# Gathers of two graph stages issued in short bursts, with a wait for landing between bursts

## The chip, the cores and the metric

The kernel runs on one core of a Trainium2 chip. The metric is the device time of one execution in microseconds (us). Three timed executions of the kernel before gave 1164.7, 1166.24 and 1171.68 us; their median, 1166.24 us, is the time before.

## The reference

The input is `x` (3125 nodes, 256 features) with 50000 edges `src`, `dst`; `dst` is drawn so that low node numbers are frequent and high ones rare. Four layers follow each other, each adding its result to `x` after a layer norm and a ReLU. What matters here:

```python
h = relu(layernorm(x))                      # layer 0: hypergraph convolution, twice
m   = segment_sum(xt[src], dst) * Binv      # mean by destination ("mean")
out = segment_sum(m[dst], src) * Dinv       # mean by source, back ("scatter")
...
h = relu(layernorm(x))                      # layer 1: recurrent (GRU) stage
red = segment_sum(h[src] + relvectors[rel], dst)
x = x + gru_cell(red, h, w_ih, w_hh, b_ih, b_hh)
...                                         # layer 2: graph convolution; layer 3: attention
```

Layer 0 has two such convolutions, so there is a second mean and a second scatter. The changed gathers belong to the second mean and to the segment sum of the recurrent stage.

## The kernel before

The 3125 nodes are 25 tiles of 125. A first part builds a matrix of edge counts (`adj`) in on-chip memory, one 8-bit count per pair of nodes. A segment sum is then a chain of matmuls of TensorE: for each destination tile 25 matmuls, one per source tile, over features kept in `pairA` or `pairB` as high and low halves of 16 bits (512 columns).

For the last tiles, which few edges reach, another way is used. For tiles 14 to 24 ("far" tiles) the sources of their edges are listed in `far_src`, 128 per list, 9 to 12 lists per tile. One **gather** is one indirect DMA issued by GpSimd (POOL), which fetches the 128 rows of one list (1 KB each) from the tensor `pairs` in the chip's memory into a slot; TensorE multiplies it with a one-hot matrix (`hots`). The second mean does so for tiles 18 to 24 (68 gathers, numbered 0 to 67, 10 or 9 per tile), the recurrent stage for tiles 14 to 23 (104 gathers). Slots are few: 24, fewer as the mean goes on, and 28 in the recurrent stage, so that a gather may have to wait for TensorE to be done with an older one (semaphore `F["used"]`).

The order of the tiles is written out. The second mean (`MEAN_ORDER`) computes six near tiles, then far tile 18, then two near tiles and one far tile in turn, and ends with far tile 24. `mean2` (L1065, matmuls L1072) does near tiles, `far_mean2` (L1077, matmuls L1085) far ones; it waits until all gathers of its tile have landed. The recurrent stage (`GRU_ORDER`) works through pairs of tiles; `far_sums` (L1088, matmuls L1100) adds the far ones, `gru` (helper L593) near ones, `turn_hold` (L1161) and `cell` (L1163 to L1183, matmuls L1175 to L1181) do the dense part. `cell` needs a copy that ScalarE makes of the turned state (`turned_out`, L1414, copy L1421). Between the mean and the recurrent stage is the second scatter (`back2`, helper L635). The first scatter, `back1`, uses the same helper.

Each engine has its own instruction stream and executes it in order. POOL's part, `gpsimd` (L941), is: after the first scatter's work it waits until `pairs` is stored (L981), issues all 68 gathers of the second mean one after another (L982, 983), computes the deviations of the second scatter, and then the recurrent stage begins (L987). There, tile by tile, it issues the gathers of `GRU_PACE` (20 at the first tile, 5 at each later one until none is left) and then one `deviation` (L944: small operations at L947, L950, L953). A deviation waits for a variance from VectorE; ScalarE's normalisation (L1439) waits for it, and ScalarE's later work, L1421 among it, is queued behind.

`gather` (L966) waits for a free slot and issues at L969. `rest` (L972) makes POOL wait until the gather given to it has landed. Before the change it is called only among the first 20 gathers of the recurrent stage, ahead of every fifth. ScalarE and SyncE issue the other transfers of these stages on their own queues (saved matrix rows, moved means, old states); none of them goes through POOL's queue.

Of the kernel before, what the change touches and what calls it, by code (L numbers as in the profile page):

```python
# [112 lines left out]
def list_of(tile):  # L113

    at = sum(LISTS[:tile - FAR])
    return range(at, at + LISTS[tile - FAR])
# [120 lines left out]
BURST = 5  # L237
# [34 lines left out]
def wait_past(eng, sem, value):  # L272

    if not (isinstance(value, int) and value <= 0):
        eng.wait_ge(sem, value)
# [341 lines left out]
def main(k, built):  # L617
# [53 lines left out]
    def gathered(n):  # L671

        return rings[next(v.stage for v in VISITS if v.start <= n < v.stop)][HOME[n][0]]

    def landed(q):

        return far_in[q % len(far_in)], 16 * sum(v.stop - v.start for v in VISITS[q % len(far_in):q + 1:len(far_in)])
# [263 lines left out]
    def gpsimd(pool):  # L941
        g = nc.gpsimd

        def deviation(i, st, S, var, rstd, nmr=None, scale=None):  # L944
            per = 1 if scale is None else 2
            pool.wait_ge(S[var], i + 1)
            g.tensor_tensor(st[:, 9:10], st[:, 8:9], k.mhalf[:, 0:1], ALU.pow).then_inc(S[rstd], 1)  # L947
            if scale is not None:
                pool.wait_ge(S[rstd], 2 * i + 1)
                g.tensor_tensor(st[:, 9:10], st[:, 9:10], scale, ALU.mult).then_inc(S[rstd], 1)  # L950
            if nmr is not None:
                pool.wait_ge(S[rstd], per * (i + 1))
                g.tensor_tensor(st[:, 10:11], st[:, 7:8], st[:, 9:10], ALU.mult).then_inc(S[nmr], 1)  # L953
# [5 lines left out]
        def gathers(stage):  # L959

            for q, visit in enumerate(VISITS):
                if visit.stage == stage:
                    for n, s in zip(range(visit.start, visit.stop), list_of(visit.tile)):
                        yield q, n, s

        def gather(q, n, s):  # L966

            wait_past(pool, F["used"], max(HOME[n][1] + 1, VISITS[q - 3].stop if q >= 3 else 0))
            g.indirect_dma_start(gathered(n), None, d["pairs"], bass.IndirectOffsetOnAxis(ap=k.far_src[:, s:s + 1], axis=0)  # L969
                                 ).then_inc(landed(q)[0], 16)  # L970

        def rest(q, n, s):  # L972

            sem, value = landed(q)
            pool.wait_ge(sem, value - 16 * (VISITS[q].stop - n - 1))
# [3 lines left out]
            pool.wait_ge(rowed[i % 4], 16 * (i // 4 + 1))  # L979
            g.tensor_copy(slots[64:128, i % 4, PAIRS - 1, 0:P, 0], slots[0:64, i % 4, PAIRS - 1, 0:P, 1]).then_inc(LATE["joined"][0], 1)  # L980
        pool.wait_ge(M["stored"], 32 * TILES)  # L981
        for one in gathers(0):  # L982
            gather(*one)
        for i in range(TILES):
            deviation(i, k.st[i % 2], B, "var", "rstd", "nmr")

# [2 lines left out]
        waiting = gathers(1)  # L989
        for i in range(TILES):  # L990
            for m, one in enumerate(itertools.islice(waiting, GRU_PACE[i])):
                if m and m % BURST == 0:
                    rest(*before)
                gather(*one)
                before = one
            deviation(i, k.st[i % 2], G, "var", "rstd", "nmr", k.dinvu[:, GRU_ORDER[i]:GRU_ORDER[i] + 1])
# [586 lines left out]
    def vector(dve):  # L1583
# [386 lines left out]
        dve.wait_ge(*after("flagged", 1))  # L1970

    return Stage(sync, gpsimd, vector, scalar, tensor)


# [1707 lines left out]
```

## Time and profile before

| | |
|---|---|
| median of 3 executions | 1166.24 us |
| profiled execution, its own time | 1167.58 us |
| span of the profile | 1164.0 us |
| mean granted clock of TensorE | 0.988 |
| gathers at L969 | 172 |

The span runs from the first to the last recorded instruction; the profiled execution's own time is 3.58 us longer. The page is one execution of the program. Its first part gives the busy time of each engine, its fourth the chain of work that ended last. Timelines list instructions of an engine in order of time; "x22" means that 22 neighbouring ones are merged, and a bracket gives the idle time before the row and what ended it. "issue" stands there when the engine waited for nothing that the profile shows. PEclk is the clock that TensorE was granted, as a share of 2.4 GHz. The time of a DMA row on POOL is that of issuing, not that of the transfer.

### The profile page before, as it was taken

Reading aid. Unit: us, or ns where it says so; the run is one execution under the profiler, and the core shown is the slowest. Engines: PE = TensorE matmul, PEld = TensorE weight load, DVE = VectorE, ACT = ScalarE, POOL = GpSimd, SP = SyncE. Lnnn points to the kernel's source line nnn. Section 1 sums busy time; section 2 is a strip of 40 time slices with the busy share of each in tenths; the row PEclk is TensorE's granted clock in tenths of the full one; section 3 lists DMA queues with packets and bytes.
Section 4 is the critical chain, followed back from the end, with each engine's and each line's share of the span. In section 5 each row is a group of like instructions: output and inputs, shape, how many; then the busy total and the mean of one; then the engine's idle time right before and its main releaser. Section 6 shows DMA issues by size and latency. Waiting matters only on the chain.

```text
span 1164.0 us, 22253 instructions
## 1 busy us (share of the span) xinstructions
PE 1095.2 (94%) x8583; PEld 844.8 (73%) x8583; DVE 698.3 (60%) x2225; ACT 400.8 (34%) x881; POOL 347.0 (30%) x502
## 2 busy tenths in 40 slices
PE   0899999989998997999999999999999999999997
PEld 0466656668887873666888888766676777888985
DVE  7998878964454654622354553254455564876875
ACT  3766665437664610222122121131222221212224
POOL 7421120111000006545011111665575311254310
PEclk9999999999999998999999999999999999999998
DMA  5210010035797723344555543333343231122103
GB/s 187 82 48 20 19 27 20 15 72 170 182 209 171 168 71 113 115 124 119 168 163 187 173 148 115 99 114 99 102 133 103 78 106 56 38 65 69 38 11 114
DMA packets 114283, 119.59 MB, mean 103 GB/s; under 512 B 55032, under 2 KB 92803, under 8 KB 114158
## 3 DMA queue, kind: packets, MB, share of 16 engines
q1 hardware_dynamic: 94876, 77.60, 24.5%
q0 software_dynamic: 12032, 27.45, 8.5%
q10 hardware_dynamic: 7262, 13.04, 3.3%
q8 instruction: 70, 1.15, 0.4%
q14 instruction: 43, 0.35, 0.1%
HBM read 65.33 MB, written 35.50 MB: 87 GB/s over the span
## 4 chain that ended last, share of the span: by engine, by line
PE 79%; DVE 12%; issue 3%; POOL 2%; DMA 1%; ACT 1%; SPq 0%; DVEq 0%; ACTq 0%; POOLq 0%
PE ps L635 21%; PE ps L593 16%; PE ps L1072 9%; PE ps L2457 8%; PE ps L1041 4%; PE ps L1175 3%; PE ps L1177 3%; PE ps L2499 2%; PE ps L1100 2%; PE ps L1202 2%; PE ps L1181 2%; PE ps L1179 2%; PE ps L1085 1%; PE ps L1271 1%; DMA adj<-in_dst_rows,adj 1%
## 5 line engine op out<-in xcount | busy, mean ns | idle before, releaser
L635 PE MATMUL ps<-big,pairB 128*128 128x250 fp8e4 (+1 forms) x2600 | 281.4, 269 | 7.1 <-issue 5.1
L635 PEld LDWEIGHTS ps<-big,pairB 128*128 128x128 f16 x2600 | 247.4, 98 | 40.2 <-issue 7.1
L2457 PE MATMUL ps<-pairA,adj 125*125 125x512 f16 x625 | 188.9, 385 | 0.2 <-ACT adj L2386 0.2
L947 POOL TENSOR_TENSOR st<-st,mhalf 125x1 f32<-125x1 f32 x76 | 49.1, 646 | 324.5 <-DVE st L1742 324.2
L593 PE MATMUL ps<-adj,pairB 125*128 125x250 fp8e4 (+1 forms) x1600 | 140.7, 248 | 1.2 <-DVE pairB L1804 1.2
L593 PEld LDWEIGHTS ps<-adj,pairB 125*128 125x128 f16 x1600 | 127.4, 98 | 14.3 <-DVE pairB L1804 1.5
L2386 ACT ACTIVATE adj<-ps 125x450 fp8e4<-125x450 f32 (+6 forms) x191 | 98.2, 520 | 78.4 <-PE ps L2499 65.5
L1072 PE MATMUL ps<-pairA,adj 125*125 125x512 f16 x450 | 103.8, 388 | 7.8 <-issue 7.5
L2457 PEld LDWEIGHTS ps<-pairA,adj 125*125 125x125 fp8e4 x625 | 79.0, 139 | 38.3 <-issue 2.0
L1072 PEld LDWEIGHTS ps<-pairA,adj 125*125 125x125 fp8e4 x450 | 62.6, 140 | 47.5 <-issue 13.6
L593 PE MATMUL ps<-adj,pairA 125*128 125x250 fp8e4 (+1 forms) x800 | 84.3, 264 | 1.8 <-issue 1.5
L593 PEld LDWEIGHTS ps<-adj,pairA 125*128 125x128 f16 x800 | 73.7, 98 | 10.4 <-issue 2.8
L969 POOL DMA_INDIRECT pairB<-t_pairs,far_src x70 | 68.7, 981 | 26.7 <-issue 17.7
L1353 ACT ACTIVATE whh<-adj 125x1625 fp8e4<-125x1625 fp8e4 (+1 forms) x50 | 75.1, 1501 | 0.9
L2130 POOL TENSOR_TENSOR xin<-work,xin 125x256 f16<-125x256 f32 x25 | 21.2, 848 | 169.7 <-ACT xin L2411 169.7
L1771 DVE TENSOR_TENSOR big<-ps,gates_b 125x512 f32<-125x512 f32 x25 | 17.2, 686 | 64.3 <-PE ps L1181 64.3
L1041 PE MATMUL ps<-W,work 128*125 128x256 f32 x200 | 51.9, 382 | 1.9 <-ACT work L1365 1.9
L1724 DVE SCALAR_TENSOR_TENSOR work<-ps,rsB,work 125x256 f32<-125x256 f32 x25 | 12.0, 481 | 61.7 <-ACT work L1388 50.7
L980 POOL COPY big<-big 64x125 fp8e4<-64x125 fp8e4 x25 | 8.3, 338 | 136.5 <-DMA big<-adj 136.5
L1175 PE MATMUL ps<-whh,W 128*125 128x512 f32 x100 | 47.1, 593 | 0.0
L1177 PE MATMUL ps<-wih,work 128*125 128x512 f32 x100 | 47.0, 592 | 0.0
L1598 DVE SCALAR_TENSOR_TENSOR work<-ps,rsD,b 125x256 f32<-125x256 f32 x25 | 12.1, 484 | 56.5 <-PE ps L1041 56.4
(374 smaller groups left out, 1863.5 us busy)
## 6 DMA issues: line engine op xcount, KB each, us to landing
t_adjTp<-big SPq DMA_DIRECT2D x25, 416.0 KB, 3.9
big<-t_adjTp ACTq DMA_DIRECT2D x25, 416.0 KB
pairB<-xin SPq DMA_DIRECT2D x100, 64.0 KB, 2.0
t_pairs<-pairA SPq DMA_DIRECT2D x50, 112.0 KB
t_xh<-work SPq DMA_DIRECT2D x13, 256.0 KB
pairB<-in_x SPq DMA_DIRECT2D x5, 640.0 KB, 9.9
t_h0p<-pairB SPq DMA_DIRECT2D x5, 640.0 KB
work<-t_xh SPq DMA_DIRECT2D x25, 128.0 KB
```

Of the source, the lines that this page charges most:

```text
L593: last = pe.matmul(out, src[:, j, FEAT * part + 128 * c:FEAT * part + 128 * (c + 1)], rhs(j, tiles), start=(n + part == 0 and not begun), ...
L635: last = pe.matmul(out, half_pair(k, m, b)[:, FEAT * part + 128 * c:FEAT * part + 128 * (c + 1)], slots[:, s:s + n, m, 0:P, b], start=star ...
L947: g.tensor_tensor(st[:, 9:10], st[:, 8:9], k.mhalf[:, 0:1], ALU.pow).then_inc(S[rstd], 1)
L969: g.indirect_dma_start(gathered(n), None, d["pairs"], bass.IndirectOffsetOnAxis(ap=k.far_src[:, s:s + 1], axis=0)).then_inc(landed(q)[0], 16)
L1041: last = pe.matmul(k.ps[0:P, 6 + i % 2, 0:FEAT], stationary(i // 2 % 2, i, c), w[:, c, :], start=(c == 0), stop=(c == KC - 1))
L1072: last = pe.matmul(k.ps[0:P, t % 4, :], k.adj[:, j, PITCH * i:PITCH * i + P], k.pairA[:, j, :], start=(j == 0), stop=(j == TILES - 1))
L1100: last = pe.matmul(k.ps[0:128, bank, at:at + P], x[:, FEAT * part + 128 * c:FEAT * part + 128 * (c + 1)], hots[s], start=False, stop=True, ...
L1175: pe.matmul(gate, hT[p % 2][:, i % 2, c, :], k.whh[:, c, 0:2 * FEAT], start=(c == 0), stop=False)
L1177: pe.matmul(gate, stationary(p % 2, i, c), k.wih[:, c, 0:2 * FEAT], start=False, stop=(c == KC - 1))
L1353: s.activation(junk[:, 0:(j1 - j0) * P].rearrange("p (j c) -> p j c", c=P), cols[:, i, j0:j1, 0:P], ACT.Copy, saturate=False, accum_out=(k ...
L2386: s.activation(k.adj[:, :, PITCH * i + blk.at:PITCH * i + blk.at + blk.width], k.ps[0:P, BANK[n], 0:blk.width * TILES] .rearrange("p (n j) ...
L2457: last = pe.matmul(k.ps[0:P, 6 + t % 2, :], k.adj[:, j, PITCH * i:PITCH * i + P], k.pairA[:, j, :], start=(j == 0), stop=(j == TILES - 1))
```

## The change

POOL waits for a landing ahead of every sixth gather of the second mean (11 waits: ahead of gathers 6, 12, ..., 66), and in the recurrent stage also ahead of the first gather of every tile but the first (17 more waits, beside the three that there were). The wait is for the gather issued last. Nothing else is changed: the gathers, their slots and their order stay.

```diff
@@ -979,8 +979,11 @@
             g.tensor_copy(slots[64:128, i % 4, PAIRS - 1, 0:P, 0], slots[0:64, i % 4, PAIRS - 1, 0:P, 1]).then_inc(LATE["joined"][0], 1)
         pool.wait_ge(M["stored"], 32 * TILES)
-        for one in gathers(0):
+        for m, one in enumerate(gathers(0)):
+            if m and m % 6 == 0:
+                rest(*before)
             gather(*one)
+            before = one
         for i in range(TILES):
             deviation(i, k.st[i % 2], B, "var", "rstd", "nmr")
 
@@ -989,7 +992,7 @@
         waiting = gathers(1)
         for i in range(TILES):
             for m, one in enumerate(itertools.islice(waiting, GRU_PACE[i])):
-                if m and m % BURST == 0:
+                if (i or m) and m % BURST == 0:
                     rest(*before)
                 gather(*one)
                 before = one
```

## Rows read from the trace of the kernel before

**Rows 1.** The page, part 1: TensorE over the whole span, busy us (share) and instructions.
```profile
PE 1095.2 (94%) x8583; PEld 844.8 (73%) x8583; DVE 698.3 (60%) x2225; ACT 400.8 (34%) x881; POOL 347.0 (30%) x502
```

**Rows 2.** The page, part 4: the chain that ended last, by engine.
```profile
PE 79%; DVE 12%; issue 3%; POOL 2%; DMA 1%; ACT 1%; SPq 0%; DVEq 0%; ACTq 0%; POOLq 0%
```

**Rows 3.** TensorE's waits, whole span: line <- cause: total us, times, longest.
```profile
PE ps L1072 <- issue: 7.5, 6, 2.1
...
PE ps L1100 <- issue: 2.5, 3, 1.2
```

**Rows 4.** Timeline of POOL, second mean: start us, us, instruction, [idle before <- cause].
```profile
434.17 1.05 POOL L969 DMA_INDIRECT whh<-t_pairs,far_src  x1 [26.27 <-DMA t_pairs<-pairA]
...
461.80 0.95 POOL L969 DMA_INDIRECT pairB<-t_pairs,far_src  x1 [0.30 <-issue]
470.63 0.95 POOL L969 DMA_INDIRECT whh<-t_pairs,far_src  x1 [7.87 <-PE ps L1085]
```

**Rows 5.** Timeline of TensorE, second mean: neighbouring instructions merged, xcount.
```profile
429.15 23.34 PE L1072 MATMUL ps<-pairA,adj 125*125 125x512 f16 x106
453.59 1.10 PE L1072 MATMUL ps<-pairA,adj 125*125 125x512 f16 x4 [1.09 <-issue]
...
464.18 5.96 PE L1072 MATMUL ps<-pairA,adj 125*125 125x512 f16 x13 [0.82 <-issue]
469.97 1.03 PE L1085 MATMUL ps<-whh,adj 128*125 128x512 f16 x4
...
535.21 0.60 PE L1085 MATMUL ps<-pairB,adj 128*125 128x512 f16 x2
...
548.13 0.62 PE L1085 MATMUL ps<-W,adj 128*125 128x512 f16 x2
...
550.10 10.16 PE L635 MATMUL ps<-big,pairB 128*128 128x250 fp8e4 x93
```

**Rows 6.** Windows: length, PE, PEld, DVE, ACT, POOL busy, PEclk, DMA, GB/s.
```profile
446.00:452.00 6.00, 5.86 (x28) 3.64 (x27) 1.29 (x7) 0.00 (x0) 4.48 (x6) 1.00 0.40 113
...
458.00:464.00 6.00, 2.28 (x4) 0.54 (x3) 0.00 (x0) 0.00 (x0) 3.81 (x4) 0.50 0.40 111
```

**Rows 7.** Windows from 423 to 550 us, their sum over all thirteen.
```profile
sum 127.00, PE 118.83 PEld 73.11 DVE 52.51 ACT 22.11 POOL 67.96; mean PE 9.14 PEld 5.62 DVE 4.04 ACT 1.70 POOL 5.23
```

**Rows 8.** DMA queues from 452 to 464.2 us: packets, MB, share.
```profile
q0 software_dynamic: 477, 1.30, 38.0%
```

**Rows 9.** Timeline of POOL, recurrent stage.
```profile
732.46 0.94 POOL L969 DMA_INDIRECT big<-t_pairs,far_src  x1 [2.00 <-DMA far_rows<-t_pairs,far_src]
...
740.43 0.94 POOL L969 DMA_INDIRECT pairB<-t_pairs,far_src  x1 [2.04 <-DMA pairB<-t_pairs,far_src]
...
749.10 1.15 POOL L969 DMA_INDIRECT pairB<-t_pairs,far_src  x1 [2.73 <-DMA pairB<-t_pairs,far_src]
...
773.17 0.95 POOL L969 DMA_INDIRECT big<-t_pairs,far_src  x1 [0.32 <-remote]
...
775.42 1.02 POOL L969 DMA_INDIRECT big<-t_pairs,far_src  x1 [0.15 <-issue]
```

**Rows 10.** Timeline of TensorE, recurrent stage, two cycles of four tiles.
```profile
790.08 0.33 PE L1100 MATMUL ps<-adj,big 128*128 128x125 fp8e4 x3 [1.17 <-issue]
...
795.95 1.88 PE L1175 MATMUL ps<-whh,W 128*125 128x512 f32 x4
...
830.43 4.78 PE L593 MATMUL ps<-adj,pairA 125*128 125x250 fp8e4 x43 [1.04 <-issue]
835.04 1.88 PE L1175 MATMUL ps<-whh,W 128*125 128x512 f32 x4
```

**Rows 11.** Timeline of ScalarE, the same two cycles.
```profile
791.62 0.56 ACT L1421 COPY W<-ps 128x500 f32<-128x500 f32 x1
...
831.93 0.55 ACT L1421 COPY W<-ps 128x500 f32<-128x500 f32 x1
```

**Rows 12.** Timeline of TensorE, beginning of the first scatter stage.
```profile
263.30 11.62 PE L635 MATMUL ps<-big,pairB 128*128 128x250 fp8e4 x90 [1.87 <-DMA pairB<-xin]
```

## The prediction

> **What bounds the kernel now.** I read the page's totals first: TensorE is busy 94% of the 1164.0 us span, POOL, which issues every gather, 30% [rows 1]. The chain that ended last says the same: 79% of it is TensorE, 2% POOL, 1% DMA [rows 2]. So a wait added on POOL costs only where TensorE then waits for a gather or for something POOL does later, and the change gains only where it gives TensorE time back. Next the table of TensorE's waits: the first matmuls of the second mean (L1072) lost 7.5 us in 6 waits to "issue", the far sums of the recurrent stage (L1100) 2.5 us in 3 [rows 3]. "issue" means that no engine or DMA seen by the profile was late.
>
> The timelines show when. The 68 gathers of the second mean start at 434.17 us, and the first 22 follow each other without a pause, the last starting at 461.80; then POOL waits until 470.63 for a slot [rows 4]. TensorE runs 106 matmuls in 23.34 us, 0.220 each, up to 452.49; the remaining 22 (the first four and last thirteen are shown) end at 469.97, the last thirteen beginning at 464.18 and taking 5.96 us, over twice as long each [rows 5]. The windows give the reason for that second part: from 458 to 464 the granted clock is 0.50 against 1.00 before, so 1.2 instead of 2.4 GHz, and 4 matmul records stand where 28 stood [rows 6]. At full rate the 22 take 4.84 us and end at 457.33: this place costs 469.97 - 457.33 = **12.64 us**.
>
> The stall begins some 15 gathers into the unbroken train and ends just after its last gather. Between 452 and 464.2 us the gathers' queue (q0) holds 38% of the DMA engines [rows 8]; the same view lists but one other queue, SyncE's, and none for instructions. In the recurrent stage the first twenty gathers already go in fives with waits; later fives have only a deviation between them, and there TensorE's gaps stand: 1.17 us before 790.08, 1.04 before 830.43, and the rest of the three L1100 waits [rows 3, 10]. They sum to 2.5 + 1.04 = 3.54 us. I take both stalls to come from long trains.
>
> The Trainium skill speaks against one reading of this. In "Runtime: NRT & Kernel Launch", section "Instruction fetch mechanics", the next block of instructions is fetched while the current one executes, and the cost of a block boundary is mostly hidden. By that, gathers should not starve TensorE of instructions and shorter trains would return nothing; the trace neither shows a fetch in that window nor another cause.
>
> **What the change adds.** No transfer is added or removed. The second mean gets a wait before gathers 6, 12, ..., 66, so 11; the recurrent stage one before each later group, 17. Each waits for the landing of the gather just issued. Queued behind it on POOL are the next gathers, then the deviations that ScalarE needs.
>
> *Price of one wait.* The nearest rows are the waits that exist: POOL idles 2.00, 2.04 and 2.73 us at them instead of 0.30 between free gathers [rows 4, 9], so 1.70 to 2.43 each, 1.96 in the mean. I take 1.85, nearer the two alike. Zero as a lower bound is excluded, as the data must still arrive after POOL has finished.
>
> The skill would make it less: "DMA: Bandwidth & Descriptors", section "Anatomy of one DMA", has 2.0 us plus bytes at 436 GB/s, an estimate of 2.3 us from issue to landing for 128 KB; that would be 1.05 us per wait beyond the normal step, and the second mean would return all its 12.6 us. The rows (0.95 us of issue plus 1.70) decide against it.
>
> *Second mean, POOL's side.* All POOL work there is the 68 gathers, 67.96 us [rows 7], so 1.00 + 0.30 of gap = 1.30 per gather. Gather n then starts at 434.17 + 1.30 n + 1.85 per wait before it and lands 0.95 + 1.70 = 2.65 later. TensorE needs the far tiles' gathers as wholes: 0-9, 10-19, ..., 40-49, 50-58, 59-67. Far tiles are now visited from 469.97 to 535.21 in five steps of 13.05, the last one 12.92 later [rows 5]. Without the stall the first visit is at 457.33.
> - Gathers 9, 19, 29 land at 450.4, 467.1, 481.9; needed at 457.3, 470.4, 483.4: in time.
> - Gather 39 starts at 495.97 and lands at 498.6, needed at 496.5: 2.1 late.
> - Gather 49 lands at 515.3, needed at 498.6 + 13.05 = 511.7: 3.6 late.
> - Gather 58 lands at 528.9, needed at 528.4: 0.5 late.
> - Gather 67 starts at 434.17 + 87.1 + 20.35 = 541.6, lands at 544.3, needed at 541.8: 2.5 late.
>
> So **POOL becomes what the stage waits for**: ten gathers with their waits take about 16 us, TensorE 13 per visit. The last visit takes 1.97 us (548.13 to 550.10), so the scatter begins at 546.2 instead of 550.10: -3.9, not -12.64. What is late is the landing. A pause of that kind can also cost clock. After the 1.87 us wait at 263.30, 90 matmuls took 11.62 us [rows 12], while 93 of the same kind took 10.16 [rows 5], or 9.83 for 90: 1.8 us more. The last wait (2.5) is of that size, so I charge 1.8 once; clock lost at earlier visits falls into waits that POOL sets anyway. Second mean: **-2.1 us**.
>
> *Recurrent stage.* Now POOL pauses 1.30 us between fives, the deviation inside (774.12 to 775.42); with the wait it is 2.00 [rows 9]: +0.70 each. Of a cycle of four tiles, one five starts after a long wait for VectorE and its wait is free; two more stand ahead of the deviation on which ScalarE's turning copy hangs, so +1.40. That copy ends at 792.18 and 832.48 [rows 11], TensorE uses it at 795.95 and 835.04 [rows 10]: cover of 3.77 and 2.56. If the stalls go, TensorE arrives 1.17 and 1.04 earlier, which leaves 2.60 and 1.52, still above 1.40. So the waits are hidden, the second by 0.1 only, and the stage gains **-3.5 us**.
>
> *Sum.* -2.1 - 3.5 = -5.6. The profiled execution has 1167.58 us (span 1164.0), so 1162.0; the median shown, 1166.24, is 1.34 lower, so **1160.6**.
>
> **The rivals.**
> 1. *Forecast: trains broken, POOL late in the mean.* Its cheap end is 1.70 per wait with every gather at 0.95 + 0.30 [rows 4]: gather 67 starts at 536.6, the scatter at 541.2 without clock loss, -8.9, total -12.4, 1153.8; its dear end is rival 4. For: POOL has to add 20 us in a stage where TensorE has only 13 to give back. Chance 0.60.
> 2. *Full return.* The waits cost half of what I take, TensorE never waits: -12.6 - 3.5 = -16.1, 1150. For: the size of the stall; against: the three measured waits. It decides below 1.1 us per wait. Chance 0.15. The estimate from the skill's DMA page is this case.
> 3. *The change does not do what it says.* Stalls come from something else and stay. The last 16 gathers still cannot start before the visit at 535.21 - 12.95 = 522.3 has freed a slot; from 522.9 on 15 steps of 1.30 and 3 waits of 1.85 bring gather 67 to 548.0, landed 550.6, needed at 548.13: +2.5, with clock +4.3; the recurrent waits stay under their cover. 1168.7 to 1170.5. For: no fetch is seen in the stall. Against: it ends with the train. Chance 0.13.
> 4. *Slower: landings are slow.* The place is POOL's wait, the price 2.43. Gather 67 starts at 548.0, lands 551.4, scatter 553.3: +3.2, +1.8 of clock. In the recurrent stage +1.43 twice per cycle is 2.86, above the covers 2.60 and 1.52 by 0.3 and 1.3; over four cycles some 3 us, leaving -0.5. Together +4.5: 1170.7. It decides from about 2.2 us per wait (11 more waits of 0.35 eat the 3.9). For: one of three waits has it. Chance 0.12.
>
> **The numbers.** Within 1% is what a measurement of this kernel tells from no change (before ran from 1164.7 to 1171.68), so 1154.6 to 1177.9. Faster than that: rival 2 and a bit of 1, 0.17. Slower: no case reaches it by its own sum; 0.07 for the clock staying low over several waits, as it did once from 458 on. The rest, 0.76. The range takes in 1, 3 and 4 and cuts most of 2: 1152 to 1171.
>
> **What would show it.** In the changed trace: TensorE's "issue" waits on L1072 fall under 1 us and the granted clock stays 1.00 from 446 to 470 (else rival 3); POOL idle about 2.15 us before every sixth gather, never for a slot; TensorE waits for DMA at L1085 three or four times, 1 to 4 us each (none: rival 2); the scatter starts near 546; L1100 waits on issue gone, none on ScalarE before L1175. The forecast is wrong above all if a wait costs under 1.3 us or TensorE still stalls.

## The result, and the profile after

The kernel became slightly slower. The kernel after took 1170.2 us (median of 20 executions, 1165.25 to 1173.53), the kernel before 1166.18 us (20 executions, 1163.33 to 1171.68). The ratio is 1.0035, with a 95% interval of 1.0022 to 1.0048: about 4 us lost where 5.6 were forecast as a gain. The result lies inside the forecast's range, 9.6 us above its time.

The profiled execution of the kernel after took 1167.45 us with a span of 1164.0, as long as that of before, but 2.75 us under its own kernel's median. The two traces therefore cannot show the whole difference, only how it is put together.

Page of the kernel after, part 1 (as [rows 1]):

```profile
PE 1093.1 (94%) x8583; PEld 843.9 (73%) x8583; DVE 698.2 (60%) x2225; ACT 400.7 (34%) x881; POOL 345.7 (30%) x502
```

Kernel after, TensorE's waits over the whole span: line <- cause, total us, times, longest. The lines of the helper and of the stages stand three further down than before: L1075 answers to L1072, L1088 to L1085, L1103 to L1100.

```profile
PE ps L635 <- issue: 6.1, 6, 3.4
PE ps L1088 <- issue: 5.5, 2, 2.8
PE ps L593 <- issue: 4.3, 10, 1.0
...
PE ps L1088 <- DVE work L1727: 1.8, 1, 1.8
...
PE ps L1164 <- DMA work<-t_xh: 1.0, 1, 1.0
```

The 7.5 us of the near matmuls and the 2.5 us of L1100 [rows 3] are gone. In their place stand waits of the far matmuls (L1088), 4.3 us of "issue" at L593 (1.5 before), and one wait for a state that SyncE loads. At L1088 the releaser names mislead: TensorE is there waiting for its tile's gathers, whatever the row says ("issue", or VectorE's L1727). The three visits start 2.89, 2.82 and 4.03 us after their last gather (495.46, 513.17 and 541.29), that is, as it lands. The last packets of the third, late one end at 544.89.

**Second mean.** TensorE's timeline (as [rows 5]):

```profile
428.98 27.79 PE L1075 MATMUL ps<-pairA,adj 125*125 125x512 f16 x128
456.60 1.03 PE L1088 MATMUL ps<-whh,adj 128*125 128x512 f16 x4
...
498.35 0.40 PE L1088 MATMUL ps<-W,adj 128*125 128x512 f16 x1 [2.72 <-issue]
...
515.99 1.31 PE L1088 MATMUL ps<-whh,adj 128*125 128x512 f16 x4 [2.82 <-issue]
...
545.32 0.62 PE L1088 MATMUL ps<-W,adj 128*125 128x512 f16 x2 [1.77 <-DVE work L1727]
...
547.28 14.57 PE L635 MATMUL ps<-big,pairB 128*128 128x250 fp8e4 x134
```

All 128 near matmuls now run as one row of 27.79 us, and the first far tile is reached at 456.60 instead of 469.97. Three of the following visits then wait. From the first near matmul to the scatter it is 547.28 - 428.98 = 118.30 us; before it was 550.10 - 429.15 = 120.95 [rows 5]. Of the 12.64 us that the stall had cost, 2.65 came back.

GpSimd's timeline (as [rows 4]):

```profile
433.98 1.05 POOL L969 DMA_INDIRECT whh<-t_pairs,far_src  x1 [26.87 <-DMA t_pairs<-pairA]
...
444.08 0.95 POOL L969 DMA_INDIRECT work<-t_pairs,far_src  x1 [2.22 <-DMA work<-t_pairs,far_src]
...
502.60 0.95 POOL L969 DMA_INDIRECT whh<-t_pairs,far_src  x1 [3.68 <-DMA whh<-t_pairs,far_src]
...
541.29 0.95 POOL L969 DMA_INDIRECT work<-t_pairs,far_src  x1 [0.30 <-issue]
```

Eleven waits, 2.00 to 2.29 us but for one of 3.68; the last gather starts at 541.29 (forecast: 541.6). The long one lies beside a matrix row of 416 KB that ScalarE issues at 496.70.

Windows of the same kernel: length, PE, PEld, DVE, ACT, POOL busy, PEclk, DMA share, GB/s (as [rows 6]):

```profile
446.00:452.00 6.00, 6.00 (x29) 3.84 (x28) 3.94 (x18) 0.89 (x2) 4.16 (x5) 1.00 0.49 144
458.00:464.00 6.00, 6.00 (x30) 3.79 (x29) 5.24 (x24) 1.14 (x3) 3.32 (x4) 1.00 0.41 124
...
500.00:505.00 5.00, 5.00 (x17) 2.84 (x16) 0.91 (x2) 0.89 (x2) 1.91 (x2) 0.70 0.24 72
515.00:520.00 5.00, 4.01 (x11) 2.30 (x12) 0.11 (x1) 0.10 (x1) 3.23 (x4) 0.66 0.68 215
```

From 458 to 464 the granted clock is 1.00 (2.4 GHz) where it was 0.50 (1.2 GHz). It now falls in part of two later windows, each time right after TensorE had waited 2.7 to 2.8 us. After the last wait, of 1.77, it does not: the first 134 matmuls of the scatter take 14.57 us, as long as before.

**Recurrent stage.** TensorE's timeline (as [rows 10]):

```profile
790.39 3.39 PE L593 MATMUL ps<-adj,pairA 125*128 125x250 fp8e4 x30 [0.45 <-issue]
...
823.95 0.43 PE L1164 MATMUL ps<-ident,work 125*128 125x125 f32 x2 [0.97 <-DMA work<-t_xh]
...
906.01 0.38 PE L593 MATMUL ps<-adj,pairA 125*128 125x250 fp8e4 x2 [0.68 <-issue]
907.43 3.28 PE L593 MATMUL ps<-adj,pairA 125*128 125x250 fp8e4 x29 [1.05 <-issue]
```

The stall is still there, in smaller pieces, and one stands where none was: from 896.23 to 915.20 the kernel before took 18.97 us between the ends of two tile pairs, the kernel after 21.02 (893.82 to 914.84). GpSimd in the stage:

```profile
779.26 0.94 POOL L969 DMA_INDIRECT pairB<-t_pairs,far_src  x1 [0.30 <-issue]
...
783.27 1.03 POOL L969 DMA_INDIRECT pairB<-t_pairs,far_src  x1 [1.92 <-DMA pairB<-t_pairs,far_src]
...
788.45 0.95 POOL L969 DMA_INDIRECT pairB<-t_pairs,far_src  x1 [0.30 <-issue]
...
791.80 1.17 POOL L969 DMA_INDIRECT pairB<-t_pairs,far_src  x1 [1.26 <-DMA pairB<-t_pairs,far_src]
```

From the end of a gather to the next five it is 783.27 - 780.20 = 3.07 and 791.80 - 789.40 = 2.40 us, where 2.00 was forecast.

### The profile page after: what moved, and what is told of

Same layout as the page of the kernel before. It is cut to its first block, busy times and chain, and to the rows that moved or that the text cites. A ratio compares the mean times of both kernels' runs of the same rounds, so it can differ in the third digit from the quotient of the medians.

```text
span 1164.0 us, 22278 instructions
## 1 busy us (share of the span) xinstructions
PE 1093.1 (94%) x8583; PEld 843.9 (73%) x8583; DVE 698.2 (60%) x2225; ACT 400.7 (34%) x881; POOL 345.7 (30%) x502
## 3 DMA queue, kind: packets, MB, share of 16 engines
q8 instruction: 70, 1.15, 0.4%
## 4 chain that ended last, share of the span: by engine, by line
PE 78%; DVE 13%; issue 3%; POOL 2%; ACT 2%; DMA 1%; SPq 0%; DVEq 0%; ACTq 0%; POOLq 0%
PE ps L635 21%; PE ps L593 16%; PE ps L1075 8%; PE ps L2460 8%; PE ps L1044 4%; PE ps L1178 3%; PE ps L1180 3%; PE ps L2502 2%; PE ps L1205 2%; PE ps L1103 2%; PE ps L1088 2%; PE ps L1184 1%; PE ps L1182 1%; PE ps L1274 1%; DMA adj<-in_dst_rows,adj 1%
## 5 line engine op out<-in xcount | busy, mean ns | idle before, releaser
L2460 PE MATMUL ps<-pairA,adj 125*125 125x512 f16 x625 | 188.5, 384 | 0.2 <-ACT adj L2389 0.2
L593 PE MATMUL ps<-adj,pairB 125*128 125x250 fp8e4 (+1 forms) x1600 | 140.7, 248 | 1.2 <-DVE pairB L1807 1.2
L593 PEld LDWEIGHTS ps<-adj,pairB 125*128 125x128 f16 x1600 | 127.4, 98 | 14.3 <-DVE pairB L1807 1.5
L1075 PE MATMUL ps<-pairA,adj 125*125 125x512 f16 x450 | 99.4, 381 | 0.0
L593 PE MATMUL ps<-adj,pairA 125*128 125x250 fp8e4 (+1 forms) x800 | 86.2, 264 | 4.6 <-issue 4.3
L1075 PEld LDWEIGHTS ps<-pairA,adj 125*125 125x125 fp8e4 x450 | 62.2, 138 | 36.3 <-issue 1.6
L593 PEld LDWEIGHTS ps<-adj,pairA 125*128 125x128 f16 x800 | 73.5, 98 | 15.4 <-issue 8.0
L1727 DVE SCALAR_TENSOR_TENSOR work<-ps,rsB,work 125x256 f32<-125x256 f32 x25 | 12.1, 482 | 58.8 <-ACT work L1391 50.2
```

The lines of the kernel that those rows point to most:

```text
L593: last = pe.matmul(out, src[:, j, FEAT * part + 128 * c:FEAT * part + 128 * (c + 1)], rhs(j, tiles), start=(n + part == 0 and not begun), ...
L1075: last = pe.matmul(k.ps[0:P, t % 4, :], k.adj[:, j, PITCH * i:PITCH * i + P], k.pairA[:, j, :], start=(j == 0), stop=(j == TILES - 1))
L2460: last = pe.matmul(k.ps[0:P, 6 + t % 2, :], k.adj[:, j, PITCH * i:PITCH * i + P], k.pairA[:, j, :], start=(j == 0), stop=(j == TILES - 1))
```

## The experiments

Two lengths are read from each trace. "Mean" is from the first near matmul of the second mean to the first of its scatter. "Recurrent" is from the last matmul group of the first recurrent tile (L1181; L1184 where lines are shifted) to that of the last tile. Their bounds for before are 429.15, 550.10 and 740.40, 954.47. A dash means that the part is as before.

| kernel | mean, us | recurrent, us | before, median us | ratio (95% interval) |
|---|---|---|---|---|
| before | 120.95 | 214.07 | 1166.18 | |
| after | 118.30 | 216.51 | 1166.18 | 1.0035 (1.0022 to 1.0048) |
| e1 sixes, mean alone | 119.61 | - | 1167.01 | 1.0001 (0.9984 to 1.0017) |
| e2 fives, recurrent alone | - | 218.23 | 1167.01 | 1.0036 (1.0018 to 1.0054) |
| e3 twelves, mean | 112.78 | - | 1167.01 | 0.9937 (0.9914 to 0.9959) |
| e4 sixes by a short operation | 117.64 | - | 1167.01 | 0.9970 (0.9954 to 0.9987) |
| e5 tens, mean | 118.23 | 223.74 | 1177.62 | 0.9957 (0.9937 to 0.9978) |
| e6 eights, mean | 113.90 | 222.57 | 1177.62 | 0.9919 (0.9899 to 0.9939) |
| e7 recurrent, one wait in four | - | 226.05 | 1177.62 | 1.0017 (1.0000 to 1.0034) |
| e8 mean, plain transfers | 107.07 | - | 1177.62 | 0.9871 (0.9847 to 0.9895) |
| e9 recurrent, short operation | - | 215.42 | 1166.43 | 1.0016 (1.0000 to 1.0031) |
| e10 recurrent, plain | - | 208.00 | 1166.43 | 0.9946 (0.9930 to 0.9961) |
| e11 recurrent, plain, waits | - | 208.01 | 1166.43 | 0.9949 (0.9926 to 0.9972) |
| e12 eights by a short operation | 112.02 | - | 1166.43 | 0.9931 (0.9906 to 0.9955) |
| e13 mean, plain, paced | 107.07 | - | 1164.34 | 0.9910 (0.9885 to 0.9936) |
| e14 recurrent, wait inside the five | - | 216.07 | 1177.97 | 0.9931 (0.9907 to 0.9955) |
| e15 waits inside and at the edge | - | 227.53 | 1177.97 | 1.0054 (1.0028 to 1.0079) |
| e16 e12 and e14 together | 112.03 | 214.74 | 1166.02 | 0.9933 (0.9915 to 0.9952) |
| e17 e14 again | - | 212.01 | 1166.02 | 1.0003 (0.9988 to 1.0019) |
| e18 before, unchanged | 119.96 | 214.67 | 1166.02 | 1.0004 (0.9982 to 1.0026) |

On two chips (that of e5 to e8, and that of e14 and e15) the kernel before took 1178 us; on the others 1164 to 1167. The recurrent stage, unchanged in e5 and e6, is 223 us long there against 214: that chip stalls more in this stage. Ratios are each against the kernel before on the same chip.

A length is that of one execution. Where the mean is as before (ten traces, on chips near 1166 and at 1178 alike) it takes 119.58 to 121.67 us; the recurrent stage as before takes 212.98 to 214.92 in six traces on chips near 1166, with 3.4 to 4.4 us of waits on "issue" listed in it. A difference inside these bounds says nothing by itself.

### The two halves apart: e1 and e2

```diff
-        for one in gathers(0):          (e1: this part of the change alone)
+        for m, one in enumerate(gathers(0)):
+            if m and m % 6 == 0:
+                rest(*before)
...
-                if m and m % BURST == 0:  (e2: this part alone)
+                if (i or m) and m % BURST == 0:
```

> Only the 11 waits of the second mean; the recurrent stage as before. Theory A (the loss of the whole change sits in the recurrent stage): this half gains, as the trace of the changed kernel has the scatter 2.8 us earlier: 1162 to 1164 us, ratio 0.996 to 0.998. Theory B (the late landings and the clock that falls with them cost more in most executions than in the profiled one, the recurrent stage is neutral): 1169 to 1171, ratio 1.003 to 1.004.

> Only the 17 waits of the recurrent stage; the second mean as before, with its stall. Theory A: slower by what the first half gives plus the measured 4 us: 1171 to 1174, ratio 1.004 to 1.007. Theory B: 1165 to 1167, ratio 0.999 to 1.001. In the trace, stalls of TensorE on issue in L593 or L1103 of 3 to 5 us say that the waits there do not break them; under 1 us say that they do.

The mean's part gives nothing either way, where each theory had expected a shift (1162 to 1164, or 1169 to 1171): e1 took 1166.53 us, and its stage of 119.61 us lies among those of kernels with an unchanged mean. The recurrent part costs 0.0036 x 1167 = 4.2 us (2.1 to 6.3). Together that is the whole result, 4.1. TensorE's waits in e1, 423 to 550 us:

```profile
PE ps L1088 <- issue: 8.8, 2, 6.2
PE ps L1088 <- DVE work L1727: 1.6, 1, 1.6
```

The stall of the near matmuls is gone and waits for late gathers have taken its place, 10.4 us of them (7.3 in the kernel after, with the same code: one wait was 6.2 us here). TensorE's waits in e2, 728 to 950 us:

```profile
PE ps L593 <- issue: 5.8, 8, 1.0
PE ps L1161 <- DMA work<-t_xh: 1.3, 1, 1.3
```

The stalls of the kernel before (4.0 us listed in that stretch: L1100 2.5, L593 1.5) grew to 5.8. The wait for a loaded state (`t_xh`) cannot be put down to the added waits: with the recurrent stage unchanged it is 1.1 us in e1 and 0.5 in e18. So the step "the stalls go" is false in this stage. The stage is 3.3 to 5.3 us longer than in the unchanged traces.

### How far apart should the waits be in the mean: e3, e5, e6

```diff
+            if m and m % 12 == 0:       (e3; e5: m % 10; e6: m % 8)
+                rest(*before)
```

> The second mean with a wait ahead of every twelfth gather (5 waits, not 11), the recurrent stage as before. By the working of the prediction POOL then has 5 x 1.85 = 9 us to add where TensorE gives 12.6 back: gather 67 lands at about 533, before it is needed at 535.5, and the stall, which set in after some 15 gathers, should not appear. Theory A (POOL's added time ate the gain): 1154 to 1157, ratio 0.990 to 0.993, scatter start near 538. If a train of 12 already stalls TensorE: 1160 to 1168.

> Second mean with a wait ahead of every tenth gather (6 waits), recurrent stage as before. The run with twelves gave 0.9937 and its trace still had TensorE stalls on issue of 4.6 us, late in a train of twelve. Theory A (waits cost through POOL's lateness, trains of over some ten gathers cost through stalls): gather 67 lands near 534.9, 0.6 us before it is needed; stalls under 2 us; 1157 to 1160, ratio 0.991 to 0.995. Rival (a landing near 500 us is late whenever ScalarE's matrix row is loaded then, so tens lose as sixes do): 1162 to 1166.

> The same with a wait ahead of every eighth gather (8 waits). Theory A: POOL 3.2 us late at the last visit by the prediction's working (gather 67 lands at 538.7, needed 535.5), between sixes and twelves: 1159 to 1163, ratio 0.994 to 0.998. Rival (the length of a train alone decides, shorter is better): at or below the run with twelves, 0.990 to 0.993.

With twelves the first far tile is again reached without a stall; then a stall comes in the second train. TensorE's timeline of e3:

```profile
465.80 0.38 PE L1075 MATMUL ps<-pairA,adj 125*125 125x512 f16 x1 [1.40 <-issue]
467.90 4.05 PE L1075 MATMUL ps<-pairA,adj 125*125 125x512 f16 x18 [1.72 <-issue]
```

The whole span has 4.6 us of such waits there in e3, 4.9 in e5, none in e6. With eights two visits still wait for their gathers, 0.70 us and, at the 416 KB row, 4.07. Timeline of e6:

```profile
510.28 1.05 PE L1088 MATMUL ps<-whh,adj 128*125 128x512 f16 x4 [4.07 <-issue]
```

Fewer waits make POOL less late, and the stage shortens by 7 to 8 us against before in e3 and e6. Their ratios (0.9937 and 0.9919) cannot be told apart, and they are from two chips. Tens gave less. Their listed stall is as short as that of twelves, but the clock fell with it. Window of e5 (as [rows 6]):

```profile
470.00:480.00 10.00, 6.08 (x14) 2.28 (x14) 1.14 (x6) 0.00 (x0) 6.32 (x7) 0.60 0.38 105
```

In e3 the granted clock is 1.00 all through the stage. In e5 the 50 near matmuls that start at 459.92 end at 481.22, after 21.3 us, where the kernel after takes 10.8 for the same 50. The stage takes 107.07 us in a trace without any stall (e8, e13, below), so these 10.5 us are nearly all that 118.23 has above it. The expectations held in part. Twelves fell between the two ranges given; tens had 4.9 us of stall where under 2 were expected; eights came out where the rival had put them ("the length of a train alone decides", 0.990 to 0.993), not where POOL's lateness would (0.994 to 0.998).

### Is it the landing or the pause: e4, e9, e12

GpSimd waits for nothing; a small operation of its own (1.88 us in e4 and about as long in e12, 0.7 in e9) stands in place of each landing wait.

```diff
+            if m and m % 6 == 0:        (e4; e12: m % 8)
+                g.tensor_tensor(k.pause[...], k.ones[0:P, 0:9], k.mhalf[:, 0:9], ALU.pow)
...
+                if i and m == 0:          (e9, in the recurrent stage)
+                    g.tensor_tensor(k.pause[...], k.ones[0:P, 0:2], k.mhalf[:, 0:2], ALU.pow)
```

> In place of the landing wait, POOL does one small operation of about 1.8 us ahead of every sixth gather of the second mean; nothing waits for a landing. The recurrent stage as before. If a break in POOL's issuing is enough: trace and time as in the run with the waits in sixes alone (1162 to 1164), no issue wait of TensorE at its near matmuls. If the landing itself matters: the issue waits near 452 us are back, 1166 to 1170.

> Recurrent stage: in place of the 17 landing waits one small operation of POOL of some 0.6 to 0.7 us ahead of each later group of five; second mean as before. If the loss comes from POOL being later (by about 0.7 us per group), whatever it does in that time: as in the run with the waits, ratio 1.002 to 1.005. If it comes from the waits as waits: 0.999 to 1.001.

> Second mean with a POOL operation of 1.8 us, not a landing wait, ahead of every eighth gather; recurrent stage as before. The waits in eights gave 0.9919. If breaks of the issue are what counts and late landings cost: at or below that, 0.988 to 0.992. If the landing matters: 0.994 to 0.998.

In the mean the near matmuls do not stall in e4 or e12, although gathers are never waited for. A fixed pause in issuing is thus enough. Whether it must be long enough for the transfers to land is not shown, as it is. GpSimd in e4:

```profile
437.41 0.95 POOL L970 DMA_INDIRECT work<-t_pairs,far_src  x1 [0.30 <-issue]
438.42 1.88 POOL L985 TENSOR_TENSOR pause<-ones,mhalf 125x9 f32<-125x9 f32 x1
440.49 1.02 POOL L970 DMA_INDIRECT work<-t_pairs,far_src  x1 [0.19 <-issue]
```

From the end of one gather to the next it is 440.49 - 438.36 = 2.13 us, and 2.00 to 2.29 at a landing wait. A shorter pause was not tried in the mean. The pause differs from the wait where a landing is late: it stays 2.04 us beside the 416 KB row, where the wait took 3.68. e4 came out as expected for a pause that suffices (1163.59 us). e12 at 0.9931 lies between the two ranges given for it.

In the recurrent stage the pause alone does not help either: L594 waits 3.3 us on "issue". The ratio of e9, 1.0016, lies between the ranges for "POOL is later" and "the waits as waits", and decides neither.

### The indirect form itself: e8, e10, e11, e13

Part of the computation is changed in these four: a plain transfer fetches 128 neighbouring rows, not those of the list, so these are other rows and the stage's result is another. e8 and e13 do so in the second mean, e10 and e11 in the recurrent stage; e11 has the 17 added waits besides.

```diff
+            if q < 7:                    (e8, e13; e10, e11: q >= 7)
+                g.dma_start(gathered(n), d["pairs"][128 * (n % 24):128 * (n % 24) + 128, :]).then_inc(landed(q)[0], 16)
+                g.tensor_tensor(k.pause[:, n:n + 1], k.ones[0:P, 0:1], k.mhalf[:, 0:1], ALU.pow)   (e13 only)
+                return
```

> The kernel before, but each gather of the second mean is a plain transfer of 128 neighbouring rows of the same size, issued by POOL into the same slot; the lists of indices are not used, so the result of this stage is of other rows. No waits added. If TensorE's stall near 452 us comes from the amount of data on POOL's queue: still there, 7 to 9 us of issue waits at its near matmuls. If it comes from the indirect form (indices read, one row at a time): gone, and the time falls by 8 to 13 us.

> Recurrent stage without added waits, but each gather is a plain transfer of 128 neighbouring rows into the same slot (the lists are not used, the result of this stage is of other rows). If the indirect form starves TensorE here as in the second mean: its issue waits of 4 to 9 us at the far sums and near matmuls go, ratio 0.990 to 0.996. If the stalls are the far sums' own: unchanged, 0.999 to 1.001.

> The same plain transfers, with the 17 landing waits of the change. If the waits lose because they shift and stretch the trains that starve TensorE: no loss against the run with plain transfers alone (equal within 0.15%). If they lose by delaying POOL's deviations and what hangs on them: 2 to 4 us above it, unless the shorter issue of plain transfers leaves room.

> In the second mean every gathered tile is fetched by a plain transfer of the same 128 rows (rows taken in order, not by the list), and a one-column operation of GpSimd behind each holds the pace near the 1.25 us of the gathers, so that the train is about as long in time as in the kernel before; the recurrent stage is as before. If TensorE's stall comes from the indirect form of the transfers: no idle time on 'issue' over 1 us in the second mean, ratio 0.985 to 0.990 as with plain transfers at their own pace. If it comes from the length in time of GpSimd's unbroken train, whatever its form: idle time on 'issue' of 5 us or more from about 452 us on, ratio 0.996 to 1.000.

All stalls vanish. In e8 the 22 first transfers took only some 12 us, so a short train could have been the reason. e13 stretches it. Its GpSimd timeline:

```profile
452.23 0.58 POOL L971 DMA_DIRECT2D pairB<-t_pairs  x1
452.83 0.68 POOL L972 TENSOR_TENSOR pause<-ones,mhalf 125x1 f32<-125x1 f32 x1
453.38 0.58 POOL L971 DMA_DIRECT2D pairB<-t_pairs  x1
```

GpSimd is busier than with gathers and starts a transfer every 1.15 us. TensorE of e13:

```profile
427.51 27.79 PE L1077 MATMUL ps<-pairA,adj 125*125 125x512 f16 x128
...
534.58 14.57 PE L636 MATMUL ps<-big,pairB 128*128 128x250 fp8e4 x134
```

It never waits in the stage. And its DMA queue of the gathers from 452 to 464.2 us (packets, MB, share) holds as much as before's [rows 8]:

```profile
q0 software_dynamic: 500, 1.40, 41.1%
```

The packets are about as large too, 2.7 and 2.8 KB. So the stall comes from neither the bytes, nor their rate, nor GpSimd's being busy: it comes with the indirect form. Two things change with that form and are not told apart: the rows are scattered instead of neighbouring, and GpSimd issues for 0.95 us instead of 0.58. And e13 has a small operation behind each transfer; e8 has 22 in a row without one, but in 12 us. A plain train both unbroken and as long in time was not run. The ratio of e8 is a larger gain than expected (15.2 us against 8 to 13), that of e13 just misses the range given (0.985 to 0.990), both within their intervals.

In e11 the 17 waits cost nothing when the transfers are plain (208.01 against 208.00 us). That does not clear them of delaying GpSimd, since its shorter issues leave room. The same deviation in e10, then in e11:

```profile
778.80 0.67 POOL L947 TENSOR_TENSOR st<-st,mhalf 125x1 f32<-125x1 f32 x1 [2.90 <-DVE st L1745]
```

```profile
774.55 0.67 POOL L947 TENSOR_TENSOR st<-st,mhalf 125x1 f32<-125x1 f32 x1 [2.55 <-DVE st L1745]
```

GpSimd is early in both and waits for VectorE, while with gathers most deviations follow the fifth gather at once. What e11 shows is that the waits are free where GpSimd has time to spare.

The stall of this stage is larger than the waits listed: 214.07 - 208.00 = 6.07 us in the kernel before, 5.0 to 6.9 against the six unchanged traces; the runs of e10 give 6.3.

### Where in the recurrent stage: e7, e14, e15, e17, e18

```diff
-                if m and m % BURST == 0:
+                if (i % 4 == 3 or m) and m % BURST == 0:              (e7)
+                if m and (m % BURST == 0 or (i and m == 3)):          (e14, e17)
+                if (i or m) and (m % BURST == 0 or (i and m == 3)):   (e15)
```

> Of the 17 waits of the recurrent stage only the four ahead of the first group after the free one of each cycle (tiles 3, 7, 11, 15 in order) stay; second mean as before. If each wait delays POOL, and through ScalarE and VectorE the load of old states, by its 0.7 us: a quarter to a third of the loss of the full set, ratio 1.000 to 1.002. If the stalls of TensorE move with any shift of the gathers: 1.002 to 1.005.

> In the recurrent stage GpSimd waits for the landing of the third gather of each later five before it issues the fourth (17 waits in the middle of a five, none at its edge). Between its second and third tile pair, and three more times, the kernel before loses 1.0 to 1.8 us to 'issue' at the fourth or fifth gather that falls beside TensorE's short matmuls. If four or five gathers in a row are what stalls TensorE there: those waits under 1.5 us in total over the stage instead of 4.0, ratio 0.995 to 0.999. If the stall comes with indirect gathers however they are grouped: 'issue' 3.5 to 6 us in total as with waits at the edges, ratio 1.001 to 1.006.

> Waits both at the edge of every later five and before its fourth gather (34 more than in the kernel before). If shorter bursts stop the stall: no idle time on 'issue' in the recurrent stage, but GpSimd about 3 us later per tile than before, so that waits for its deviations or for gathers may show instead; ratio 0.996 to 1.003. If grouping does not matter: 'issue' of 3.5 us or more beside these, ratio 1.004 to 1.012.

> The wait in the middle of the fives again, beside an unchanged kernel before with a profile of its own on the same chip. If the gain holds whatever the chip: 0.991 to 0.996. If it is as large as what the unchanged kernel loses to 'issue' in the recurrent stage on that chip: 0.991 to 0.996 where the unchanged kernel takes 1175 us or more, 0.998 to 1.004 where it takes about 1166.

> The kernel before, unchanged, for its profile on this chip: ratio 0.998 to 1.002. Where it takes about 1166 us, 'issue' in the recurrent stage near the 4.0 us seen before; where it takes 1175 us or more, 8 us or more there.

Listed by time, TensorE's recurrent stalls begin at the fourth or fifth gather of a five that lies beside the short matmuls (L593, L1100). The cycle that did not stall in the kernel before had its five broken there by a wait for a slot. GpSimd, kernel before:

```profile
903.88 1.17 POOL L969 DMA_INDIRECT big<-t_pairs,far_src  x1 [1.94 <-PE ps L1100]
```

In the kernel after, five gathers follow each other from 900.34 to 905.42 at that place, and TensorE stalls. e14 puts the wait inside the five, e17 repeats it beside e18. TensorE's waits of e18, then of e17, 728 to 960 us:

```profile
PE ps L593 <- issue: 3.0, 4, 1.1
PE ps L1100 <- issue: 1.4, 2, 1.2
PE ps L1161 <- DMA work<-t_xh: 0.5, 1, 0.5
```

```profile
PE ps L1100 <- DMA pairB<-t_pairs,far_src: 1.8, 2, 1.5
PE ps L1100 <- DMA big<-t_pairs,far_src: 0.9, 1, 0.9
PE ps L1100 <- DMA b<-t_pairs,far_src: 0.2, 1, 0.2
```

The waits on "issue" are gone (1.6 us of them were left in e14, at the end of the first twenty gathers, which stay in fives): five in a row is too many there, two and three with a pause between are not. But TensorE now waits for late gathers, 2.9 us, and the ratio is 1.0003. The two traces make e17 look better, 212.01 against 214.67 us, but e18's is of an execution 2.6 us above its median. On the chip where the kernel before takes 1178 us the same edit gives 0.9931. A longer stall to win back there would explain it, as e5 and e6 show one on such a chip. The kernel before was not profiled beside e14, but there is an estimate: e14's mean (121.15 us) and the stretch from its scatter to the recurrent stage (190.32, before 190.30) are as in the kernel before, so the 8.4 us between the medians should lie in the recurrent stage, which gives 216.07 + 8.4 = 224.5 us for it unchanged, close to the 223 of e5 and e6. With both waits (e15) nearly all "issue" is gone and gathers are late by over 12 us, so its 1.0054 is not the case expected for such a ratio, that grouping does not matter. e7 kept fives whole and stalls by 10.0 us, with the clock granted 0.83 from 790 to 800 us; its ratio of 1.0017 fits the smaller cost that was expected, but the interval (1.0000 to 1.0034) does not tell the two expectations apart.

### The best version: e16

> Both best parts together: in the second mean a short operation of GpSimd behind every eighth gather (nothing waited for), in the recurrent stage the wait before the fourth gather of each later five. If the two gains add as measured apart (0.9931 each): ratio 0.984 to 0.989. If the gain of the wait in the middle belongs to a chip on which the kernel before stalls longer, and is nothing elsewhere: 0.990 to 0.996 where the kernel before runs near 1166 us.

0.9933, all of it from the mean: adding e14's part gave nothing on this chip. Of the versions that do the whole computation, e3, e6, e12, e14 and e16 (0.9919 to 0.9937) cannot be told apart by their ratios, and e14's was not seen again in e17. By the length of the mean the short operation every eighth gather comes first, if by little (112.02 and 112.03 us; waits in twelves 112.78, in eights 113.90). It makes the kernel some 8 us faster.

## Why the prediction was wrong

**The stall of the mean comes from long trains: right**, and sharper than told. It needs indirect gathers (e8, e13), and a pause in issuing of 2 us suffices to break it (e4).

**The price of a wait, 1.85: right on the whole.** The eleven idle times average 2.25 us, less 0.30 is 1.95; without the one of 3.68, which the prediction had no term for, it is 1.81. That gather 67 started on the forecast is partly luck: the waits took 1.1 us more in all, the gathers 1.3 less, as a free step was 1.28 us and not 1.30.

**POOL becomes what the mean waits for: right.** Gather 39 started at 495.46 (forecast 495.97) and 49 at 513.17 (512.7), 67 at 541.29 (541.6). TensorE waits 2.72, 2.82 and 1.77 us at three visits (forecast 2.1, 3.6, 2.5 with 0.5 in between). Two terms were off, in opposite directions. The scatter began at 547.28, forecast 546.2, as the last gather landed about 4.0 us after its start and not 2.65. The 1.8 us charged for the clock after that wait were not lost: 134 matmuls in 14.57 us, as before. The profile gives -2.65 for the stage and the runs of e1 0.1 us (-1.9 to +2.0); -2.1 lies between the two, just outside the interval of e1. So the mechanism held, the size did not come out in the runs: the part that was to give 2.1 us gave nothing that can be measured. Rival 2 falls, as POOL was late.

**Recurrent stage, "if the stalls go ... -3.5 us": this step failed.** It measured +4.2 us (2.1 to 6.3, e2), and this is the sign of the result. The sign named for it, that the waits of L1100 on "issue" go, came true, and 4.3 us stood at L593 instead: it named a line where it meant a stage. Three things were in the step:
- That what breaks a train of 22 also helps between fives. The kernel before already paused 1.30 us between them, and a longer pause at the same edge changed nothing: within each five nothing was touched, and five beside short matmuls suffice to stall TensorE (e14, e17).
- That the stall is 3.54 us. It is 6.07 (e10): the table of waits lists only part of it, and the sum left out 0.4 us of what it lists.
- The landing. The pause was taken as 2.00 from [rows 9] and measured 2.40 and 3.07, as the last gather of a five landed 3.4 to 4.0 us after its start instead of 2.9. POOL's later gathers then fell into a stretch that had been free of a stall (2.05 us lost in one cycle).

That the stalls stay is shown. What the 4.2 us of e2 consist of is shown in part: the listed waits on "issue" give 1.4 to 2.4 of them (5.8 against 3.4 to 4.4 unchanged), and the rest has no row.

**The cover of ScalarE's copy: held.** ScalarE, kernel after:

```profile
791.84 0.56 ACT L1424 COPY W<-ps 128x500 f32<-128x500 f32 x1
```

It ends at 792.40, TensorE uses it at 793.62 and waits for nothing there.

**The rivals.** The result, 1170.2, lies within rival 3 (1168.7 to 1170.5) and 0.5 below rival 4 (1170.7). Rival 3 said that the stalls stay. In the mean that is false (granted clock 1.00 from 446 to 470, all 128 matmuls in one row), and its loss there, 2.5 to 4.3 us, did not occur; in the recurrent stage it is what happened, though rival 3 put nothing on it. Rival 4 came near by another way: a landing was slow once in the mean, and its recurrent sum still had the stalls gone. No ScalarE cover broke, which was its mechanism. Both times came out by luck.

**The two places of the Trainium skill.** Landing took 3.16 us from the start of issue in the row shown (440.92 to 444.08), not the 2.3 that is worked out for this size from "DMA: Bandwidth & Descriptors", section "Anatomy of one DMA"; as a price per wait the measurement decides against it. From the end of GpSimd's row (441.87) it is 2.21 us, so the difference is about the 0.95 us of issuing. Of "Runtime: NRT & Kernel Launch", section "Instruction fetch mechanics", the trace agrees in that no queue of instructions stands in the stall's window; the conclusion drawn from it, that shorter trains would return nothing, is wrong.

**What stays open:** by what path an indirect gather holds TensorE up. The profile shows no releaser, and no run here separates the making of its transfers, the reading of its list and the scattered rows. Open too are whether a pause must outlast the landing, why the recurrent stall grows with waits at the edges, and why two chips stall more.

## What to carry to other kernels

A resource that stalls TensorE without a releaser in the profile is best measured by swapping the suspect's form at equal pace (e13), before its remedy is priced. A wait breaks only the train it stands inside: see how long the pieces are that remain, and beside which matmuls they fall. And a break on an engine with little spare time pays only as often as needed: of the same stall, a landing wait at every sixth gather gave back nothing and a pause 3.5 us, at every eighth a pause gave 8.

## What the runs showed of the hardware

- Indirect gathers of 128 rows of 1 KB, one every 1.25 us, stall TensorE's issue; plain transfers of 128 neighbouring rows every 1.15 us do not (e13). Beside matmuls of 512 columns (0.22 us each) the first stall came after some fifteen in a row in the kernel before; breaks of 2 us after every twelve or ten still left 4.6 and 4.9 us of waits later on (e3, e5), after every eight none (e6, e12). Beside the short matmuls of the recurrent stage four or five in a row were enough.
- The same kernel took 1164 to 1167 us on some chips and 1178 on two. In the traces of e5 and e6, on one of the latter, the recurrent stage was 9 us longer, again in waits on "issue" (8.9 us at L1103 and L593 in e5, 4.0 in the kernel before).
